# Expert stage of a decoder layer in blocks of 128 tokens: tokens stationary, weights moving, gated product transposed, weights in five pieces

**Trace summary.** How to read it: one execution, slowest core, us unless ns; L and a number is a source line. 1 busy time by engine, 2 the same in 40 slices (tenths; PEclk the granted TensorE clock), 3 DMA queues, 4 the chain that set the end, 5 groups by cost and what they waited for, 6 DMA issues and landing times. The chain is left out here.

```text
span 2140.1 us, 37477 instructions
## 1 busy us (share of the span) xinstructions
PE 1898.2 (89%) x12520; PEld 1500.4 (70%) x12521; DVE 1115.2 (52%) x1869; ACT 945.5 (44%) x2133; POOL 1251.1 (58%) x1177
## 2 busy tenths in 40 slices
PE   5897899879888998887729999999999999999998
PEld 2455555645556555564428899999999999999997
DVE  3366656787567866768333243444444444444342
ACT  2456555655466554475323232333333433433332
POOL 0577676776997669878625654444444444444443
PEclk9797899999998899887758999999999999999999
DMA  3665665755757557576124364455555555555543
GB/s 129 182 169 158 170 177 135 215 162 142 181 134 213 154 126 156 119 194 194 37 104 127 69 130 80 112 116 115 118 119 119 119 119 115 127 137 119 118 80 60
DMA packets 128798, 286.11 MB, mean 134 GB/s; under 512 B 18128, under 2 KB 18256, under 8 KB 125152
## 3 DMA queue, kind: packets, MB, share of 16 engines
q1 hardware_dynamic: 93120, 208.04, 34.8%
q0 software_dynamic: 35568, 76.70, 19.8%
HBM read 238.18 MB, written 47.84 MB: 134 GB/s over the span
## 5 line engine op out<-in xcount | busy, mean ns | idle before, releaser
L379 POOL TENSOR_TENSOR dBu<-du,bn 128x512 f32<-128x512 f32 x256 | 328.4, 1283 | 135.7 <-DVE hst L653 126.1
L386 POOL TENSOR_TENSOR hC<-hst,cn 128x512 f32<-128x512 f32 x256 | 328.0, 1281 | 34.7 <-issue 22.2
L653 DVE TENSOR_TENSOR_SCAN hst<-bank,dBu 128x512 f32<-128x512 f32 x256 | 309.0, 1212 | 69.0 <-ACT bank L451 65.4
L1483 PE MATMUL bank<-xh,w1h 128*128 128x256 f32 (+1 forms) x1728 | 276.0, 282 | 6.2 <-issue 6.2
L1431 DVE TENSOR_TENSOR a<-bank,silu 128x256 f32<-128x256 f32 (+1 forms) x216 | 91.1, 422 | 360.7 <-ACT silu L1356 356.8
L1483 PE MATMUL bank<-xl,w1h 128*128 128x256 f32 (+1 forms) x1728 | 275.9, 282 | 0.0
L1483 PE MATMUL bank<-xh,w1l 128*128 128x256 f32 (+1 forms) x1728 | 275.0, 281 | 0.0
L1298 POOL DMA_INDIRECT out<-y,gone x142 | 229.6, 1617 | 55.6 <-issue 41.2
L1483 PEld LDWEIGHTS bank<-xh,w1h 128*128 128x128 f32 (+1 forms) x1728 | 234.8, 180 | 15.0 <-issue 10.2
L1483 PEld LDWEIGHTS bank<-xh,w1l 128*128 128x128 f32 (+1 forms) x1728 | 231.9, 180 | 0.0
L1483 PEld LDWEIGHTS bank<-xl,w1h 128*128 128x128 f32 (+1 forms) x1728 | 231.4, 180 | 0.0
(11 more groups left out here) (167 smaller groups left out, 3318.6 us busy)
## 6 DMA issues: line engine op xcount, KB each, us to landing
bn<-bc_scratch SPq DMA_DIRECT2D x256, 256.0 KB, 3.9
cn<-bc_scratch SPq DMA_DIRECT2D x256, 256.0 KB, 4.6
raw<-in_w SPq DMA_DIRECT2D x18, 1408.0 KB
wqkv<-in_wqkv SPq DMA_DIRECT2D x16, 768.0 KB, 7.3
raw<-in_w SPq DMA_DIRECT2D x18, 512.0 KB
xa<-in_x SPq DMA_DIRECT2D x4, 1024.0 KB, 8.8
xb<-in_x SPq DMA_DIRECT2D x4, 1024.0 KB, 8.0
out<-xb SPq DMA_DIRECT2D x4, 1024.0 KB, 7.8
```

Of the source, the lines that this page charges most:

```text
L379: pool.tensor_tensor(dBu[:, n % RU, :], du[:, e, :], bn[:, n % BR, :], ALU.mult).then_inc(s_dBu, 1)
L386: pool.tensor_tensor(hC[:, n % RH, :], hst[:, n % RD, :], cn[:, n % BR, :], ALU.mult).then_inc(s_hC, 1)
L653: v.tensor_tensor_scan(hst[:, n % RD, :], DA[n % 2][:, :], dBu[:, n % RU, :], 0.0, ALU.mult, ALU.add).then_inc(s_scan, 1)
L1483: ins = pe.matmul(dst, wp[par][:, k, off + o:off + o + m], xp[:, k, :], start=(i == 0), stop=(i == 3 * NK - 1))
```

**Old kernel.**

- time, median of 3 runs: 2146.32 us (2141.62 to 2148.01)
- the profiled execution: 2141.82 us, span 2140.1 us
- busy share of the span: PE 89%, PEld 70%, POOL 58%, DVE 52%, ACT 44%
- stretch 1400 to 1700 us: PE busy 297.86 of 300.00 us, granted clock 1.00, DMA 55%, 120 GB/s
- stretch 0 to 1200 us: PE busy 977.75 of 1200.00 us, granted clock 0.87
- first gate matmul, last gate or up matmul: start 1122.69 us, end 2125.57 us

**Computes.**

```python
x = x + attention(layernorm(x))                       # 16 heads, rope, causal
x = x + state_space_mixer(ctx_1024, z=layernorm(x))   # 512 channels, 16 states
x = x + ffn(layernorm(x))

def ffn(x):                      # H 512, I 352, 16 experts, 6 of them per token
    xf = x.reshape(-1, H)        # 2048 tokens
    shared_out = _silu_and_mul(xf @ shared_w1.T) @ shared_w2.T      # 2 * 352 wide
    probs = softmax(xf @ gate_w.T)
    routing_weights, selected = top_k(probs, 6)
    combine = zeros((T, E)).at[arange(T)[:, None], selected].add(routing_weights)
    gate_up = einsum('th,eoh->teo', xf, w1)
    act = silu(gate_up[..., :352]) * gate_up[..., 352:]
    moe_out = einsum('te,tei,ehi->th', combine, act, w2)
    return moe_out + shared_out
```

**Change tried.** Blocks have 128 tokens. In gate and up the tokens (`xh`, `xl`) become the stationary operand and 352 weight columns move, so that a block takes 12 matmuls into `GATE` and 12 into `UP`, each with tokens on the partitions. Silu and the product are then one instruction each over 128 x 352; the product is transposed on TensorE in three pieces into `AT`, and split from there. TensorE's order is: transposes of block n, down of block n-2, gate of block n, transposes of the product of block n-1, up of block n. There is one output tile `y` and one list of rows for its scatter, `sidx`, copied by VectorE; the scatter of a block waits for that of the block before. Two tiles `xg` alternate for the gathers. The 24 writes to the slot lists that were done in fours now go one to a block. The weights of an expert are fetched and split in five pieces, each fetched as soon as its buffer is free, and the first four of them before anything else in the phase; the splits lie in the first two blocks of the expert before. Every expert takes at least two blocks.

The diff, without most of the removed lines (they stand above):

```diff
 E, I, TOPK = 16, 352, 6
 SH = 2
 NX = SH + E
-BLK = 256
-HALVES = BLK // P
+BLK = 128
 TOK = NB * S
 NBLK = TOK // BLK
 NJ = TOK // P
...
                                  (wo[:, :, :], wo_d[:, :, :])):
                     sp.dma_start(dst, src).then_inc(s_weights, 16)
                 load_wqkv(1)
-                sp.dma_start(xn_d[TOK:ROWS, :].rearrange("(t p) h -> p t h", p=P), x_d[0, :, 0:HALVES, :]).then_inc(s_init, 16)
+                sp.dma_start(xn_d[TOK:ROWS, :].rearrange("(t p) h -> p t h", p=P), x_d[0, :, 0:BLK // P, :]).then_inc(s_init, 16)
                 for b, g, s in steps():
                     n = number(b, g, s)
...
+        gidx = [sb(f"gidx{i}", [P, 1], U32) for i in range(2)]
+        sidx = sb("sidx", [P, 1], U32)
+        xg = [sb(f"xg{i}", [P, H]) for i in range(2)]
...
+        silu = sb("silu", [P, I])
+        a = sb("a", [P, 3 * P])
...
-        y = [sb(f"y{i}", [P, H]) for i in range(HALVES)]
-        XT = bank[0:2]
-        GU = bank[2:5]
-        DOWN = bank[5:7]
+        y = sb("y", [P, H])
+        XT, GATE, UP, AT, DOWN = bank[0], bank[2], bank[3], bank[4], bank[5]
...
+        s_raw = [sem(f"s_raw{k}") for k in range(NK + 1)]
...
+        s_sidx = sem("s_sidx")
...
+        s_gate2 = sem("s_gate2")
...
+        s_at = sem("s_at")
...
+        s_y = sem("s_y")
...
-        HI_AT = ((0, 1), (2,), (3, 4), ())
-        LO_AT = ((0,), (1,), (2,), (3, 4))
...
+        PIECES = NK + 1
+        HALF_ROWS = 2 * 16
+        def reached(eng, one, value):
+            if not isinstance(value, int) or value > 0:
+                eng.wait_ge(one, value)
+        def over_experts(eng, first, cycle, finish, unroll=False):
             def expert(x, par, nxt):
...
+                last = eng.value_load(plan[0:1, bass.ds(x, 1), 0], min_val=1, max_val=NBLK - 1)
+                start = eng.value_load(plan[0:1, bass.ds(x, 1), 1], min_val=0, max_val=NX * NBLK) + SH * NBLK
+                prior = eng.value_load(plan[0:1, bass.ds(x - 1, 1), 0], min_val=1, max_val=NBLK - 1)
+                cycle(x, par, start, 0, 0, (x - 1, 1 - par, prior - 1), nxt)
+                cycle(x, par, start + 1, 1, 1, (x - 1, 1 - par, prior + 0), nxt)
+                for lo, hi in ((1, NBLK // 4), (NBLK // 4, NBLK // 2)):
+                    def pairs():
+                        with eng.Fori(lo, hi) as p:
+                            for i in range(2):
+                                with eng.If(p * 2 + i <= last):
+                                    cycle(x, par, start + (p * 2 + i), p * 2 + i, i, (x, par, p * 2 + (i - 2)), nxt)
+                    if lo == 1:
+                        pairs()
+                    else:
+                        with eng.If(last >= NBLK // 2):
+                            pairs()
             first()
             for x in range(SH):
...
+                for j in range(2):
+                    down = (x - 1, 1 - x, NBLK - 2 + j) if x else None
+                    cycle(x, x, x * NBLK + j, j, j, down, True)
                 if unroll:
...
+                    for j in range(2, NBLK):
+                        cycle(x, x, x * NBLK + j, j, j % 2, (x, x, j - 2), True)
                 else:
...
+                    with eng.Fori(1, NBLK // 2) as p:
+                        for i in range(2):
+                            cycle(x, x, p * 2 + (x * NBLK + i), p * 2 + i, i, (x, x, p * 2 + (i - 2)), True)
+            eng.wait_ge(s_table, 16)
             eng.wait_ge(s_plan, 1)
             with eng.Fori(SH // 2, NX // 2 - 1) as pair:
                 expert(pair * 2, 0, True)
                 expert(pair * 2 + 1, 1, True)
             expert(NX - 2, 0, True)
             expert(NX - 1, 1, False)
+            last = eng.value_load(plan[0:1, NX - 1:NX, 0], min_val=1, max_val=NBLK - 1)
+            start = eng.value_load(plan[0:1, NX - 1:NX, 1], min_val=0, max_val=NX * NBLK) + SH * NBLK
+            finish(start + (last + 1), last)
         with nc.Block() as block:
             @block.sync
             def _(sp):
...
+                def w1_piece(x, k):
+                    sp.dma_start(raw1[:, k:k + 1, :], w1_d[bass.ds(x, 1), :, k:k + 1, :].rearrange("a p k o -> (a p) k o")
+                                 ).then_inc(s_raw[k], 16)
+                def w2_piece(x):
+                    w2x = w2_d[bass.ds(x, 1), :, :].rearrange("a i h -> (a i) h")
+                    sp.dma_start(raw2[:, 0:2, :], w2x[0:2 * P, :].rearrange("(c p) h -> p c h", p=P)).then_inc(s_raw[NK], 16)
+                    sp.dma_start(raw2[0:I - 2 * P, 2, :], w2x[2 * P:I, :]).then_inc(s_raw[NK], 16)
                 sp.dma_start(table[:, 0:SH, :, :].rearrange("p x j c -> p x (j c)"),
                              slots_d[0:SH * TOK, :].rearrange("(x p j) c -> p x (j c)", p=P, j=NJ)).then_inc(s_shared, 16)
+                for k in range(NK):
+                    w1_piece(0, k)
                 sp.wait_ge(s_zero, 3)
...
+                w2_piece(0)
+                with sp.Fori(1, NX) as x:
+                    for k in range(NK):
+                        sp.wait_ge(s_lo, x * PIECES + (k + 1 - PIECES))
+                        w1_piece(x, k)
+                    sp.wait_ge(s_lo, x * PIECES)
+                    w2_piece(x)
             @block.gpsimd
             def _(pool):
...
+                def gather(x, n, j, side):
+                    reached(pool, s_xt, n - 1 if side else n)
                     pool.sem_inc(s_carry2, 1)
...
+                    reached(pool, s_xg, n * 16)
+                    pool.sem_inc(s_carry2, 1)
+                    pool.tensor_copy(gidx[side][:, :], table[:, bass.ds(x, 1), bass.ds(j, 1), 0].rearrange("p a j -> p (a j)")
                                      ).then_inc(s_gidx, 1)
                     pool.wait_ge(s_gidx, n + 1)
                     pool.sem_inc(s_carry2, 1)
...
+                    pool.indirect_dma_start(out=xg[side][:, :], out_offset=None, in_=xn_d[:, :],
+                                            in_offset=bass.IndirectOffsetOnAxis(ap=gidx[side][:, 0:1], axis=0)).then_inc(s_xg, 16)
+                def scatter(k):
+                    pool.wait_ge(s_out, k * 16 + HALF_ROWS)
                     pool.sem_inc(s_carry2, 1)
...
+                    pool.wait_ge(s_sidx, k + 1)
+                    pool.sem_inc(s_carry2, 1)
+                    pool.wait_ge(s_y, k + 1)
+                    pool.sem_inc(s_carry2, 1)
+                    pool.indirect_dma_start(out=out_d[:, :], out_offset=bass.IndirectOffsetOnAxis(ap=sidx[:, 0:1], axis=0),
+                                            in_=y[:, :], in_offset=None, bounds_check=ROWS - 1, compute_op=ALU.add).then_inc(s_out, 16)
                 def first():
                     pool.wait_ge(s_shared, 16)
...
+                def cycle(x, par, n, j, side, down, nxt):
+                    gather(x, n, j, side)
+                    if isinstance(n, int) and n == 0:
+                        for i in range(2):
+                            part = slice(TOK + i * (P // 2), TOK + (i + 1) * (P // 2))
+                            pool.dma_start(out_d[part, :], xn_d[part, :]).then_inc(s_out, 16)
+                        pool.memset(raw2[:, 2, :], 0.0).then_inc(s_zero, 1)
+                        pool.memset(a[:, I:3 * P], 0.0).then_inc(s_zero, 1)
+                        pool.memset(silu[:, :], 0.0).then_inc(s_zero, 1)
+                    if isinstance(n, int) and 1 <= n <= NT * TOPK:
+                        fill_slots(pool, NB - 1, n - 1, n, slot, entry, s_slot, s_slots, s_carry2, slots_d)
+                    if isinstance(n, int) and n == NT * TOPK + 3:
                         pool.wait_ge(s_slots, 16 + NB * NT * TOPK * 16)
                         pool.dma_start(table[:, SH:NX, :, :].rearrange("p x j c -> p x (j c)"),
                                        slots_d[SH * TOK:NX * TOK, :].rearrange("(x p j) c -> p x (j c)", p=P, j=NJ)).then_inc(s_table, 16)
...
+                    if not (isinstance(n, int) and n < 3):
+                        scatter(n - 3)
+                def finish(n, last):
+                    scatter(n - 3)
+                    scatter(n - 2)
+                    scatter(n - 1)
+                    pool.wait_ge(s_out, n * 16 + HALF_ROWS)
+                    pool.sem_inc(s_carry2, 1)
+                over_experts(pool, first, cycle, finish, unroll=True)
             @block.scalar
             def _(act):
                 def split_hi(x, par, n, k):
+                    act.wait_ge(s_raw[k], x * 32 + 32 if k == NK else x * 16 + 16)
                     if k == 0:
...
+                        reached(act, s_up, n)
+                    if k == NK:
+                        reached(act, s_dn, n)
                         act.activation(w2h[par][:, :, :], raw2[:, :, :], ACT.Copy).then_inc(s_hi, 1)
                     else:
...
+                        act.activation(w1h[par][:, k, :], raw1[:, k, :], ACT.Copy).then_inc(s_hi, 1)
                 def tokens(n):
...
+                    act.wait_ge(s_xt, n + 1)
```

(199 more changed lines are left out.)

147 lines of the change are left out of this document (removed).

**Effect.** The edit saved 1.5% of the run time.

The changed kernel takes 2110.43 us (median of 4 runs, 2104.98 to 2122.32) against 2145.01 us: ratio 0.9848, 95% interval 0.9811 to 0.9884, so 1.5% faster, about 35 us. The profiled execution took 2110.66 us, its span is 2108.9 us.

What follows compares the result with a forecast made beforehand. TensorE was taken to bound the expert phase, at about 6.8 us per block of 128 tokens. The terms -54 - 9 - 12 + 10 + 3 = -62 us gave 2084 us, range 2060 to 2118 us.

Steps and rivals of the forecast that it cites:

- Padding, -54 us: Routed and shared expert blocks: less padding leaves 136 blocks of 128 tokens instead of 144 halves, 54 us less.
- The form costs nothing, 6.8 us a block: Gate and up on TensorE: 24 matmuls of 352 columns plus three transposes keep 128 tokens at about 6.8 us, winning nothing.
- Start and shared experts, -21 us together: Before the routed blocks: weights sent earlier and split in pieces, 9 us; list writes spread over shared blocks, 12 us.
- An earlier fetch: Start of the expert phase: first weights sent earlier and split in pieces let gate begin some 9 us sooner.
- Spreading the list writes: Shared blocks: four list writes per block held scatters to 16.9 us instead of 13.6; spread out, about 12 us gained.
- Change of expert, +10 us: 17 changes of expert: last weight split on VectorE delays the token split, an estimated 0.6 us each, 10 us lost.
- End, +3 us for scatters that wait for one another: End of the kernel: scatters now end one after the other, costing 3 us.
- The way to a slower kernel, the single `y` tile: Eviction and scatter: if landing takes 6.5 us, blocks take some 7.6 us, losing 109 us, ending at 2190 us; slower 0.07.
- The forecast slack of half a microsecond: Single `y` tile: eviction and scatter take about 6.3 us against a 6.8 us block; slack thought to hold for most.

**Why the prediction was right in direction, and too large.**

The forecast was 2084 us, a gain of 62 us; measured was 2110.4 us, a gain of 35 us. The time lies inside the stated range of 2060 to 2118 us. By the two traces the routed blocks' work gave 63.8 us and the earlier start 20.2 us; 44.5 us went at the changes of routed expert and 8.3 us at the end, which leaves 31.2 us of span. The main cause of the gain is less padding: 104 routed blocks of 128 tokens in place of 56 of 256. With the padding put back by itself the kernel took 2161.3 us, 50.8 us more than the changed kernel, and was 0.9% slower than the kernel before. The main cause of what is missing from the gain is the price of the changes of routed expert, forecast to grow by 10 us in all; it grew by 44.5 us, from 10.5 to 55.0.

- **Padding, -54 us: right.** The step took 136 blocks of 128 tokens in place of 144, at 6.8 us. The trace has 136 blocks and a regular one takes 6.71 us; eight more cost 50.8 us on the chip.
- **The form costs nothing, 6.8 us a block: nearly right, 0.09 us too high.** 352 moving columns take the time that 256 took in proportion, and the three transposes of the product 0.33 us, not 0.41. Over the 104 routed blocks this gives 9.4 us that had been put at nothing: the routed work fell by 63.8 us, where the padding alone was to give 54. Without this unforeseen gain the miss would have been that much larger.
- **Start and shared experts, -21 us together: right as a sum.** The first routed block begins 20.2 us earlier. An earlier fetch was to give 9 us, and the first gate matmul came 11.5 us earlier (1111.23 for 1122.69 us). Spreading the list writes was to give 12 us over the shared blocks, and the shared stretch gave 8.7 us, of which 2.9 us are the shorter form (32 x 6.71 for 16 x 13.60). The 12 us was not worked out: seven blocks at 3.3 us each, as it reads, would be 23 us, and in the old trace only three shared blocks were long beside the writes, by 7.6 us in all. After the first three blocks the new ones follow at 6.71 us even while the slot lists are written, with one stall of 1.1 us at the second expert's weight split. The first three are 8.2 us too long in all. In one of them TensorE waits 3.65 us for `xl`, which stands on VectorE behind the reckoning of the plan (from 1124.99 to 1128.70 us) and a weight split.
- **Change of expert, +10 us: the step that failed.** It counted only the last weight split on VectorE, 0.6 us each. That term is real and of the right size: with block counts as constants and no routed weights fetched, 0.62 to 0.65 us were left in ten of sixteen experts, 12.4 us in all. Two terms were not counted. First, the engines' instruction streams. With the counts as constants (no reads of the plan, no conditions, no loop over experts) the kernel took 2085.4 us, 25 us less, and the idle time in the last and first blocks of experts fell from 34.0 to 0.2 us. Conditions and reads share it. With seven blocks for each expert by constants, putting the reads back cost 1.0 to 1.4 us in each first block but only 6.4 us of time (2128.1 to 2134.5 us), since other waits shrank behind them, and nearly nothing in the last blocks. The 22.1 us in the last blocks of the changed kernel come with the conditions for absent blocks and grow with the number of blocks skipped: 0.00 to 0.30 us where none is absent (in the padded kernel), 0.36 to 0.74 us where one is, 1.30 to 1.88 us where two are. The jump back of the outer loop added nothing by itself; beside conditions and reads it adds 0.4 to 1.4 us each time, an estimated 5 of the 22.1 us (three times 1.2 us behind seven blocks and three times 0.6 us behind six). Second, the next expert's weight transfers slow the gathers: leaving them out, on top of the constants, took off 17.7 us (2085.4 to 2067.7 us) and every wait for a gather. With the reads and conditions kept and the routed weights neither fetched nor split, the kernel took 2092.5 us, and the 20.3 us in the second and third blocks went to 0.0. Streams and weights overlap, so they don't add up: with the counts as constants 33.8 us fell away in the last and first blocks, and 9.8 us of it came back in the second and third, as waits for gathers.
- **Why the old kernel hid this.** It has the same kinds of reads, conditions and transfers. Its trace shows TensorE idle before gathered tiles for 0.2 us in all of the routed stretch, and 4.7 us for `al`. It gathers 256 tokens ahead, and TensorE has 13.6 us of work per gather pair; now it has 6.7 us of work per gather, which is issued 4.6 to 6.1 us ahead of its transposes in a regular block. With the counts as constants it took 3.4 us to land in the later blocks of an expert and up to 6.5 us in the third and fourth, where the weights are fetched. That its longer blocks were what hid it is argued from these figures; no run tried it.
- **End, +3 us for scatters that wait for one another: too small for the whole, which is 8.3 us, and the wrong cause for most of it.** The end of the chain after:

```profile
2089.07 0.70 ACT y L1357
...
2090.63 4.49 DMA out<-y,sidx
...
2095.26 0.70 ACT y L1357
...
2096.81 1.54 POOL out L1294
```

  The last eviction starts only when the scatter before it has landed at 2095.12 us, but TensorE's last matmul of down ended at 2094.37 us, so that this wait is at most 0.9 us. Those last nine matmuls started late, behind `al` of the last block, and took mostly 0.63 us each instead of 0.39 us: TensorE had been idle for 1.64 us, and from 2091.0 to 2094.4 us the granted clock was 0.58, between its two levels of 1.2 and 2.4 GHz. In all the last landing comes 15.4 us behind the last gate or up matmul, 3.6 us more than the 11.8 us before. The other 4.7 us are the closing DRAIN of GpSimd, before and after (its lengths in ns):

```profile
L1242 POOLq DRAIN  x1: 2427/2427/2427, 2137.4 to 2137.4; - x1
L1243 POOLq DRAIN  x1: 7135/7135/7135, 2101.5 to 2101.5; - x1
```

  It took 7.1 us in every kernel with 136 blocks and 0.7 us in the three with 144. What sets its length no run shows.
- **The way to a slower kernel, the single `y` tile: did not happen.** Landing took 4.7 us in the median and at most 5.5 us, not the 6.5 us that it needed. ScalarE does wait for it in many blocks (126.8 us in all behind 1340 us), within the slack of TensorE: regular blocks stay at 6.71 us. The forecast slack of half a microsecond held, and it was wider by about as much again, since landing took 4.7 us and not the 5.2 us of the old trace.

The Trainium skill, "Runtime: NRT & Kernel Launch", section "Instruction fetch mechanics", says that a taken branch whose target is outside the fetched window stalls the engine until the page is there, and that kernels prefer unrolling for this reason. The trace agrees in that 22 us were lost in the last blocks of 16 experts with the conditions and 0.1 us with the form without them; but the kernel that kept the loops' jumps and had no condition and no read shows no stall at them. Whether it is code being fetched or the conditions themselves that stop the stream was not separated.

**What to carry to other kernels.**

When blocks are halved, every wait that one block had hidden has half the time to hide: count the steps that happen once per group (reads of a plan, conditions, weight transfers) on each engine, not only the busy ones, and ask of each whether it fits into one short block. A prediction by busy time was right to 2% for the regular block here, and the main miss lay at 16 changes of group, 3.4 us each. Two causes of the same stall overlap: taking one away gave 24 of its 34 us, since waits behind it grew by 9.8.

**What the runs showed of the hardware that was not expected.**

Reading three numbers of a table into registers, for use as loop and semaphore values, delays VectorE: it was idle for 2.17 us before its split of the tokens, where 0.54 us is usual. Behind conditions that skip two absent blocks, with the loop's jump back, TensorE was idle for up to 2.3 us.

GpSimd's copy of one column of row numbers takes 0.18 us, but beside VectorE's long subtraction of two tiles it took ten times that. Timeline of the changed kernel:

```profile
1448.27 2.07 POOL L1279 CAST gidx<-table 128x1 uint32 x1
1448.56 1.75 DVE L1422 TENSOR_TENSOR w2l<-raw,w2h 128x1536 fp32r<-128x1536 f32 x1
```

The copy ends when the subtraction does, and the gather behind it is that much later. Nine routed experts of the changed kernel show such a copy of 1.0 to 2.3 us, each ending within 0.05 us of a subtraction for `w2l`. The Trainium skill, "GPSIMD Engine Reference", section "Specifications", says that GpSimd's SBUF interfaces are shared with VectorE, with contention from VectorE instructions that have two SBUF inputs. The two rows agree: `raw` and `w2h` are both in SBUF.
